# Queries turned two batches a step while attention runs alone, and the residual sum moved to POOL

**Profile.** The page is one execution under the profiler, slowest core; times in us unless marked ns, Lnnn a source line. Parts: engine busy times, 40 slices in busy tenths (PEclk is TensorE's granted clock), DMA queues, the critical chain, the costliest instruction groups (busy, mean ns, idle before and its releaser), DMA issues. The chain is left out here.

```text
span 524.9 us, 16730 instructions
## 1 busy us (share of the span) xinstructions
PE 496.9 (95%) x5807; PEld 402.7 (77%) x5807; DVE 321.5 (61%) x1518; ACT 276.7 (53%) x660; POOL 150.5 (29%) x274
## 2 busy tenths in 40 slices
PE   8679999998999999999999999999999899999992
PEld 8567777786888888888888888898999855555451
DVE  6668888897755566555555555444446658777420
ACT  3456667774654444554555444444333437675761
POOL 3323555534323333323332222223221101010111
PEclk9899999998999999999999999999999999999997
DMA  6565666758644464657444435436788634544200
GB/s 195 163 190 179 203 190 206 249 179 317 205 133 142 149 235 145 235 163 243 155 154 155 153 134 214 134 122 216 279 286 280 214 130 160 174 147 182 102 4 0
DMA packets 38480, 93.38 MB, mean 178 GB/s; under 512 B 5757, under 2 KB 24448, under 8 KB 32640
## 3 DMA queue, kind: packets, MB, share of 16 engines
q1 hardware_dynamic: 34848, 83.40, 47.9%
q0 software_dynamic: 3264, 8.66, 4.4%
q10 hardware_dynamic: 288, 0.28, 0.2%
HBM read 82.40 MB, written 10.43 MB: 177 GB/s over the span
## 5 line engine op out<-in xcount | busy, mean ns | idle before, releaser
L612 PE MATMUL second<-w_sb,hid 128*128 x400 | 96.4, 384 | 1.0 <-issue 1.0
L447 POOL DMA_INDIRECT out<-t_out,t_id x36 | 36.7, 1020 | 183.7 <-DVE t_id L1094 183.7
L594 PE MATMUL scores<-w_all 32*128 32x128 f32 x2048 | 76.8, 287 | 9.9 <-DVE w_all L1101 5.5
L489 ACT ACTIVATE hid<-hidden,b_now 128x128 f32<-128x128 f32 x164 | 46.7, 368 | 71.6 <-PE hidden L602 71.6
L594 PEld LDWEIGHTS scores<-w_all 32*128 32x128 f32 x2048 | 64.9, 190 | 23.8 <-issue 16.3
L522 ACT ACTIVATE p_t<-scores 128x2048 f32<-128x2048 f32 x32 | 60.1, 1877 | 38.7 <-PE scores L594 38.7
L602 PE MATMUL hidden<-t_nt,w_now 128*128 128x128 f32 x656 | 79.9, 275 | 0.0
L612 PEld LDWEIGHTS second<-w_sb,hid 128*128 128x128 f32 x400 | 72.1, 190 | 9.6 <-issue 1.9
L1101 DVE TENSOR_REDUCE w_all<-scores 128x16 f32<-128x2048 f32 x32 | 73.2, 2286 | 7.5 <-PE scores L594 6.8
L602 PEld LDWEIGHTS hidden<-t_nt,w_now 128*128 128x128 f32 x656 | 77.1, 192 | 0.4
L461 POOL TENSOR_TENSOR w_all<-w_all,b_proj_sb 128x256 f32<-128x256 f32 x32 | 23.2, 725 | 87.6 <-DMA w_all<-in_x 87.6
(11 more groups left out here) (137 smaller groups left out, 926.2 us busy)
## 6 DMA issues: line engine op xcount, KB each, us to landing
w_now<-in_w_rows SPq DMA_DIRECT2D x36, 1024.0 KB, 5.6
w_all<-in_x SPq DMA_DIRECT2D x64, 128.0 KB, 3.1
w_all<-in_ctx_heads SPq DMA_DIRECT2D x32, 256.0 KB, 3.2
w_sb<-in_w_chunks SPq DMA_DIRECT2D x16, 512.0 KB, 5.0
w_all<-in_w_rows SPq DMA_DIRECT2D x8, 1024.0 KB, 8.4
w_all<-in_ctx_rows SPq DMA_DIRECT2D x32, 136.0 KB, 3.1
t_in<-routed SPq DMA_DIRECT2D x25, 136.0 KB, 2.2
t_in<-routed SPq DMA_DIRECT2D x22, 68.0 KB, 2.1
```

The lines of the kernel that those rows point to most:

```text
L447: pool.indirect_dma_start(out=out_rows, out_offset=bass.IndirectOffsetOnAxis(ap=t_id[i % 2][:, 0:1], axis=0), in_=t_out[i % 2][:, :], in_o ...
L489: act.activation(hid[i % 2][:, n, :], src[:, c, :], ACT.Relu, bias=b1_now[i % 2][:, n:n + 1]).then_inc(hid_read, 1)
L594: last = pe.matmul(bank_s[:, PER * j + g, :], left[rows, g, :], right[rows, g, :], start=True, stop=True)
L612: last = pe.matmul(bank_y[:, 0:D], hid[i % 2][:, n, :], w2, start=(n == 0), stop=(n == FC - 1))
```

**Old kernel.**

| what | before |
|---|---|
| median of 3 runs | 526.08 us (525.13 to 527.3) |
| the profiled execution: time, span | 527.34 us, 524.9 us |
| busy share: PE, DVE, ACT, POOL | 95%, 61%, 53%, 29% |
| attention alone, 50 to 75 us: PE, DVE, ACT, POOL busy of 25 us | 24.14, 20.54, 17.66, 12.41 us |
| attention and experts, 200 to 225 us: the same | 25.00, 14.34, 12.52, 8.49 us |
| ACT, second normalisation (L519) and the copy of a 128x256 tile (L537), in attention alone | 0.59 us, 0.38 us |
| longest single wait of PE's loads in 150 to 320 us | 0.3 us, for issue |

**Task.**

```python
q = layernorm(x) in heads, k and v = ctx in heads      # H = 16, d = 16
w = softmax(q k^T / sqrt(d))                           # per head 128 x 128
x = x + (w v) @ w_proj.T + b_proj
xf = layernorm(x)
e = argmax(xf @ Wr.T + br)                             # 8 experts
x = x + (relu(xf @ W1[e].T + b1[e]) @ W2[e].T + b2[e]) # 256 -> 1024 -> 256
```

**Modification.**

- A rule `turning` says which batches' queries are turned in a step: one batch in steps up to 3, two in steps 4 to 14, one in steps 15 to 17, none from 18 on. The turned queries of up to 16 batches are kept (rings of 16 and 8 in place of 4 and 2), partly in the space into which expert weights are loaded later, so those loads change their order.
- On PE, the first of two turnings stands ahead of the shifted scores, the second where the one stood before. On ACT, the first copy and one normalisation stand ahead of the exponential; the second normalisation (`x2n`) moves behind the exponential, followed by a new copy of the projection out of PSUM.
- The residual sum moves from DVE to POOL, one step ahead of its statistics, which come first in DVE's step. The place of a token and the count `taken` move from DVE to POOL.

```diff
+PAIRS_FROM, PAIRS_TO = 4, LEAD - 2
+Q_RING = 16
+X_RING = 8
...
+    def turning(self, lag):
+
+        at = self.number - lag
+        if at < PAIRS_FROM:
+            return [b for b in [at + 3] if b >= 0]
+        if at <= PAIRS_TO:
+            return [2 * at - 1, 2 * at]
+        return [b for b in [at + PAIRS_TO] if b < NB]
+
+    def turned(self):
+
+        return max([b + 1 for at in range(FIRST, self.number) for b in Step(at).turning(0)], default=0)
...
+                if s.has(2):
+                    b = s.item(2)
+                    pool.wait_ge(xr_ready, b + 1)
+                    pool.wait_ge(proj_read, b + 1)
+                    if b >= 4:
+                        pool.wait_ge(row_out[b % 4], 16 * (b // 4))
+                    pool.tensor_tensor(row[b % 4][:, 0:D], proj_sb[:, :], xr_sb[b % 2][:, :], ALU.add).then_inc(x2_done, 1)
...
+                for b in s.turning(-2):
+                    pool.wait_ge(stats1, CHAIN * (b + 1))
+                    if b >= X_RING:
+                        pool.wait_ge(norm1, b + 1 - X_RING)
+                    pool.tensor_tensor(rs1[b % X_RING][:, :], ve1[b % X_RING][:, :], const("power"), ALU.pow).then_inc(root1, 1)
...
+                if s.has(5):
+                    b = s.item(5)
+                    pool.wait_ge(place, b + 1)
+                    pool.tensor_scalar(spot_i[b % 4][:, :], spot_f[:, :], float(E // 2 * REGION), None, ALU.add).then_inc(place_done, 1)
+                    pool.tensor_tensor(taken[:, :], taken[:, :], hot[b % 2][:, :], ALU.add).then_inc(taken_done, 1)
...
+            def normalise(b):
+
+                act.wait_ge(shift1, b + 1)
+                if b >= 2:
+                    act.wait_ge(q_turned, b - 1)
+                act.activation(q_pad[b % 2][:, :, :, 0:DH].rearrange("p g j d -> p j g d"),
+                               x_sb[b % X_RING][:, :].rearrange("p (j g d) -> p j g d", j=GROUPS, g=PER),
+                               ACT.Identity, bias=nm1[b % X_RING][:, 0:1], scale=rs1[b % X_RING][:, 0:1]).then_inc(norm1, 1)
+
+            def keep_queries(b, src):
+
+                act.wait_ge(q_turned, b + 1)
+                if b >= Q_RING:
+                    act.wait_ge(shifted_done, b + 1 - Q_RING)
+                act.activation(q_t[b % Q_RING][:, :, :], src[:, :].rearrange("p (g t) -> p g t", t=P), ACT.Copy).then_inc(q_read, 1)
+
             def step(s):
                 if s.has(1):
                     act.wait_ge(pv_done, s.item(1) + 1)
                     act.activation(pv_t[:, :, :], bank_v[:, :].rearrange("p (g t) -> p g t", t=P), ACT.Copy).then_inc(pv_read, 1)
-                if s.has(-4):
-                    b = s.item(-4)
-                    act.wait_ge(shift1, b + 1)
-                    act.activation(q_pad[b % 2][:, :, :, 0:DH].rearrange("p g j d -> p j g d"),
-                                   x_sb[b % 4][:, :].rearrange("p (j g d) -> p j g d", j=GROUPS, g=PER),
-                                   ACT.Identity, bias=nm1[b % 2][:, 0:1], scale=rs1[b % 2][:, 0:1]).then_inc(norm1, 1)
+                for b in s.turning(0)[:-1]:
+                    keep_queries(b, bank_y)
+                for b in s.turning(-1)[:1]:
+                    normalise(b)
+                if s.has(0):
+                    act.wait_ge(shifted_done, s.item(0) + 1)
+                    act.activation(p_t[:, :, :], bank_s[:, :, :], ACT.Exp, scale=SCALE).then_inc(exp_done, 1)
                 if s.has(3):
                     b = s.item(3)
                     r = row[b % 4]
                     act.wait_ge(shift2, b + 1)
                     act.activation(x2n[:, :], r[:, 0:D], ACT.Identity, bias=r[:, D + 2:D + 3], scale=r[:, D + 1:D + 2]).then_inc(norm2, 1)
-                if s.has(0):
-                    act.wait_ge(shifted_done, s.item(0) + 1)
-                    act.activation(p_t[:, :, :], bank_s[:, :, :], ACT.Exp, scale=SCALE).then_inc(exp_done, 1)
+                if s.has(2):
+                    b = s.item(2)
+                    act.wait_ge(proj_done, b + 1)
+                    if b >= 1:
+                        act.wait_ge(x2_done, b)
+                    act.activation(proj_sb[:, :], bank_m[:, 0:D], ACT.Copy).then_inc(proj_read, 1)
                 if s.has_full(0):
                     i = s.tile(0)
                     act.wait_ge(b1_set, i + 1)
                     if i >= 2:
                         act.wait_ge(y_done, i - 1)
                     relu(i, 0, bank_h)
-                if s.has(-3):
-                    b = s.item(-3)
-                    act.wait_ge(q_turned, b + 1)
-                    src = bank_y if s.number < LEAD - 1 else bank_m
-                    act.activation(q_t[b % 4][:, :, :], src[:, :].rearrange("p (g t) -> p g t", t=P), ACT.Copy).then_inc(q_read, 1)
+                for b in s.turning(0)[-1:]:
+                    keep_queries(b, bank_y if s.number < LEAD - 1 else bank_m)
+                for b in s.turning(-1)[1:]:
+                    normalise(b)
...
-            def turn_queries(s):
-
-                b = s.item(-3)
+            def turn_queries(s, b):
+
                 pe.wait_ge(norm1, b + 1)
                 if s.number < LEAD - 1:
                     bank = bank_y
                     if s.has(4):
                         pe.wait_ge(n_read, s.item(4) + 1)
-                    elif s.has(-2):
-                        pe.wait_ge(q_read, s.item(-2) + 1)
+                    if b >= 1:
+                        pe.wait_ge(q_read, b)
                 else:
                     bank = bank_m
-                    pe.wait_ge(x2_done, s.item(2) + 1)
+                    pe.wait_ge(proj_read, s.item(2) + 1)
                 parts = q_pad[b % 2][:, :, :, :].rearrange("p g j d -> p g (j d)")
                 turn(bank, 0, [parts[:, g, :] for g in range(PER)]).then_inc(q_turned, 1)
...
+                for b in s.turning(0)[:-1]:
+                    turn_queries(s, b)
...
-                if s.has(-3) and s.number != -2:
-                    turn_queries(s)
+                if s.number != -2:
+                    for b in s.turning(0)[-1:]:
+                        turn_queries(s, b)
...
-                        pe.wait_ge(q_read, s.item(-3) + 1)
+                        for q in s.turning(0)[-1:]:
+                            pe.wait_ge(q_read, q + 1)
                     else:
                         bank = bank_m
-                        if s.has(-3):
-                            pe.wait_ge(q_read, s.item(-3) + 1)
+                        if s.turning(0):
+                            pe.wait_ge(q_read, s.turning(0)[-1] + 1)
                         elif s.has(2):
-                            pe.wait_ge(x2_done, s.item(2) + 1)
+                            pe.wait_ge(proj_read, s.item(2) + 1)
...
+                if n3:
+                    dve.wait_ge(x2_done, b3 + 1)
+                    if b3 >= 1:
+                        dve.wait_ge(stats2, CHAIN * b3)
+                    dve.bn_stats(st2[:, :], row[b3 % 4][:, 0:D]).then_inc(stats2, 1)
+                    dve.wait_ge(stats2, CHAIN * b3 + 1)
+                    if b3 >= 2:
+                        dve.wait_ge(shift2, b3 - 1)
+                    dve.bn_aggr(mv2[b3 % 2][:, :], st2[:, :]).then_inc(stats2, 1)
+                    dve.wait_ge(stats2, CHAIN * b3 + 2)
...
-                if n2:
-                    r2 = row[b2_ % 4]
-                    dve.wait_ge(proj_done, b2_ + 1)
-                    dve.wait_ge(xr_ready, b2_ + 1)
-                    if b2_ >= 4:
-                        dve.wait_ge(row_out[b2_ % 4], 16 * (b2_ // 4))
-                    dve.tensor_tensor(r2[:, 0:D], bank_m[:, 0:D], xr_sb[b2_ % 2][:, :], ALU.add).then_inc(x2_done, 1)
...
-                if n5:
-                    dve.wait_ge(place, b5 + 1)
-                    dve.tensor_scalar(spot_i[b5 % 4][:, :], spot_f[:, :], float(E // 2 * REGION), None, ALU.add).then_inc(place_done, 1)
-                    dve.tensor_tensor(taken[:, :], taken[:, :], h5, ALU.add).then_inc(taken_done, 1)
...
-        KEEP_W1 = [LEAD + 4, LEAD + 6, LEAD + 8, NB - 2, NB + 1, NB + 2, NB + 4, NB + 6]
+        KEEP_W1 = [LEAD + 9, LEAD + 13, NB + 1, LEAD + 3, LEAD + 6, NB + 2, NB + 4, NB + 6]
```

More of the change, by code:

```diff
@@ L175, in under @@
             return w1_all[:, e, :, :].rearrange("p k f -> p (k f)")[:, first:first + width]
-        x_sb = [under(3, D * i, D) for i in range(4)]
         q_pad = [under(3, 4 * D + 512 * i, 512).rearrange("p (g j r) -> p g j r", g=PER, j=GROUPS) for i in range(2)]
-        q_t = [under(4, 512 * i, 512).rearrange("p (g t) -> p g t", t=P) for i in range(4)]
+        q_t = [under(e, 512 * i, 512).rearrange("p (g t) -> p g t", t=P) for e in (4, 0, 1, 2) for i in range(4)]
         k_t = [under(5, 512 * i, 512).rearrange("p (g t) -> p g t", t=P) for i in range(4)]
@@ L191, in build @@
         st1, st2 = sb("st1", [P, 6], F32), sb("st2", [P, 6], F32)
[L192 to L195, removed]
```

(130 more changed lines are left out.)

**Forecast.** One PSUM tensor of scores was taken to bound attention alone, and PE from step 16 on. About 5.7 us lost less 5 us saved gave 0.7 us more: 527.0 us, range 521.8 to 533.0 us.

**After the run.** The kernel now needs 0.89% less time.

| what | before | after |
|---|---|---|
| median | 526.08 us (524.62 to 529.9, 11 runs) | 521.98 us (520.37 to 523.74, 11 runs) |
| ratio after to before | | 0.9911, 95% interval 0.9892 to 0.9931 |
| profiled execution: time, span | 527.34, 524.9 us | 522.6, 520.8 us |
| busy: PE, DVE, ACT, POOL | 496.9, 321.5, 276.7, 150.5 us | 493.4, 325.4, 284.1, 187.8 us |
| a step of attention alone, exponential to exponential | 6.92 us | 7.14 us |

The kernel is 0.9% faster, where I had forecast 0.2% slower. The time lies inside the stated range, the direction was wrong.

What follows compares the result with a forecast made beforehand.

Steps and rivals of the forecast that it cites:

- The loop through the one score tensor: Attention alone: scores, row maximum, shifted scores and exponential, with handover, bound a step at about 6.9 us.
- about 5 us: Steps 18 to 28: eleven turnings leave PE, saving 11 x 0.45 us.
- together nearly 0.5 us in 11 steps: Steps 4 to 14: ACT's delay plus the added turning's push; with 0.15 us in steps 3 and 15, about 5.7 us lost.
- the delay by ACT: Steps 4 to 14: the queries' copy ends later, so PE turns x2n and all up to the shifted scores 0.3 us later.
- the turning's own overhang: Steps 4 to 14: a 0.44 us turning with 0.20 to 0.3 us of room pushes the shifted scores back about 0.17 us.
- My own strongest way to the other side: Attention alone: closer ACT overlap and early DVE maxima, step grows only 0.2 us, about 523.3 us; faster by over 0.5%, 0.24.
- DVE's relief is worth nothing: Steps 18 to 28: relieving DVE gains nothing, since DVE does not bound those steps.

Runs made afterwards that it cites:

- the second pair: The kernel before and the changed kernel, both unchanged, profiled again on one chip; 525.76 us and 521.61 us.

**Why the prediction was wrong.**

**The main cause of the gain.** Eleven turnings of queries left the stage in which PE never waits, where each was worth its whole length, and went to a stage in which PE stood waiting for others, where each cost half of it. With profiles on one chip, the eleven steps from exponential 18 to 29 fell from 151.79 to 146.95 us, 0.44 us each, and the nine steps from 4 to 13 rose from 62.26 to 64.27 us, 0.22 us each. The four steps where the experts begin gave another 1.17 us (36.08 to 34.91 us), for another reason told below. The turnings alone, with sum, statistics and places left on DVE, took 523.3 and 523.5 us in two comparisons (0.9951 and 0.9955 of before); all of the change took 521.6 to 522.0 us, and the relief of DVE by itself (residual sum and places moved to POOL, the sum's statistics first on DVE, but one turning a step as before) took 528.7 us, not less than before. Why that last kernel is 2.6 us slower than before stays open in part: its profile lost 5 us behind attention, where the padding rows of the table landed late.

**What was right.** The loop through the one score tensor (scores, maximum, shifted scores, exponential) sets a step of attention alone: with the relief alone the shifted scores still started 0.15 us after the maximum ended. A turning holds PE for 0.44 us beside the experts, and 11 of them were worth 4.84 us, where I had written about 5 us. The copy of the projection on ACT does delay PE's turning of x2n, by 0.23 us where I had 0.3 us.

**The step that failed: "together nearly 0.5 us in 11 steps".** I added the delay by ACT (0.3 us) to the turning's own overhang (0.17 us), as if everything on PE behind the turning of x2n moved with it. A step rose by 0.22 us. In the profile before, PE already waited right behind that turning: DVE's addition of the turned maxima ended 1.46 us after the exponential, and the transposes of the attention output, which overwrite what it reads, started 0.15 us after that and 0.46 us after the turning of x2n (the weight load between them shows 0.23 us of idle time, labelled as issue). With the sum off DVE the addition ended 0.90 us after the exponential, the transposes followed the turning by 0.25 us, so PE started on the weighted values 1.94 us after the exponential against 1.95 us before. ACT's delay was paid from the wait that DVE's relief freed. The shifted scores started 4.01 us after the exponential against 3.81 us, so what was left of my sum is the turning's overhang, 0.20 us where I had 0.17 us. Over the nine steps from 4 to 13 the loss was 2.0 us, where nearly 0.5 us a step would have been about 4.4 us. With neither the copy nor the relief (the turnings alone) the step is 7.14 us too: there PE turned x2n 1.16 us after the exponential and then waited for the addition as before. Once the relief is there, this overhang can be had back, because it stands only as long as ACT's delay uses up what the relief freed: with the projection's copy put behind the queries' copy a step took 6.94 us, PE turned x2n 1.16 us after the exponential without a wait for ACT, and the kernel took 519.35 us. My own strongest way to the other side, that a step grows by only 0.2 us because DVE hands over early, named the size that came, and its total of about 523.3 us (its terms add to 523.4) came within 1.4 us. Half of its reason did not come: ACT's delay was 0.23 us, hardly less than I had. It also left out what DVE's relief is worth where the experts begin. I had given the whole outcome, faster by over 0.5%, a chance of 0.24.

**A second step that failed: "DVE's relief is worth nothing".** I said it of the steps beside the experts, where it is true, and looked at none between the stages. Where the experts begin, DVE picks the tiles besides its work for attention, while PE isn't full yet. There the relief is worth 1.66 us: exponentials 13 to 17 took 36.57 us with the turnings alone and 34.91 us with all of the change (36.08 us before). With the turnings alone PE waited 0.57 and 0.91 us there for DVE's addition. By the medians it is 1.9 us on one chip (521.61 against 523.47 us). The relief has a price there too: in step 15, the first whose queries are turned into the PSUM tensor that the projection is read from, PE waited 1.23 us for ACT's copy of the projection, and the step up to the next exponential took 8.59 us against 8.19 us with the turnings alone.

**The price on ACT.** The Trainium skill ("PSUM — Partial Sum Buffer", The four PSUM rules) states that GpSimd cannot touch PSUM. No run here tries it; the changed kernel agrees in form, since the sum on POOL came with a copy of the projection on ACT, 0.37 us long. I had that copy in the sum, but not that its place was free to choose.

**DVE's work on POOL.** The Trainium skill ("Perfetto Trace Analysis", Optimizing Scalar/DVE Operations) warns that moving work between DVE and GpSimd might not help, because they share an SBUF read port. Here it helped by 1.9 us on one chip once the turnings were moved, and not by itself (528.7 us). DVE's reciprocal of a 128x16 tile took 0.26 us in the changed kernel against 0.23 us with the turnings alone; whether the port is behind that was not tried.

**What the two first profiles alone would have told wrong.** Their spans differ by 4.1 us, like those of the second pair, but by another sum: the one of before had the clock at half (1.2 GHz) from 122.0 to about 125.3 us, which made exponentials 14 to 17 take 30.50 us instead of 28.98 us, and that of the changed kernel had a 0.41 us instruction of DVE that took 1.82 us at 119.74 us, which made the same stretch take 29.02 us instead of 27.77 us. What held that instruction up stays open.

**What to carry to other kernels.**

Work moved out of a stage where an engine never waits is worth its full length; what it costs in the other stage is read from that stage's order, instruction by instruction: find the wait that ends last after each delay, since a delay in front of an existing wait costs nothing, and two delays at different places are not added. A small copy that was put in to make a move possible deserves its own look at where it stands in the queue: here its place was worth some 2.3 to 2.6 us of 522 (519.35 us against 521.6 and 522.0 us, measured in separate comparisons at 0.9869, 0.9926 and 0.9911 of the kernel before). Price a relief in every stage, the steps between two stages too, and compare profiles stretch by stretch on one chip before you give a span's difference to a cause.

**What the runs showed of the hardware.**

The granted clock fell to 0.50 (1.2 GHz) between 19.0 and 20.7 us in every profile. PE was idle for 2.81 us about then: in the kernel before up to 19.42 us, with the fall at about 19.6 us, and in the run with the relief alone up to 19.93 us, with the fall at about 19.0 us, while PE still waited. The clock stayed low to about 23 us in some profiles and to between 27 and 29.5 us in others, and the first step between two exponentials took from 7.39 to 8.65 us. A second dip stood at 122 us in one profile of the kernel before and from 124.7 to about 128.3 us in that of the relief alone. In the kernel before it came and went between runs of the same program: PE had waited 1.09 us at 119.7 us in the profile that had it, and 0.94 us at 120.2 us in the one that had not. The dip lengthened one set of shifted scores from 1.17 to 2.09 us. Over 19 runs the kernel before had mean clocks from 0.985 to 0.996 and times from 524.56 to 527.97 us, so a single pair of runs could not have shown a difference of 2 us.
